# Block attention without TensorE transposes: weights summed by the exponentials, normalized on GpSimd, turned by VectorE in 32x32 blocks

## The chip, the cores and the metric

One Trainium2 chip, eight cores. The 32768 token rows are split evenly, so each core computes 4096 rows and the same program runs on all eight without exchange. The metric is the device time in microseconds of the slowest core, as the median of several runs.

## The reference

One layer, attention and then a gated feed-forward part, each between a layer norm of its input and a layer norm of its output, with a residual add. The attention is unusual: it runs over the 16 heads of one token, not over tokens. The rotary step turns queries and keys of a token by the same angles and so leaves their products as they are.

```python
def attn(x):
    q = x @ Wq + bq                                  # B, T, H=16, Dh=64
    kv = (x @ Wdown + bdown) @ Wup + bup             # k, v per head
    q, k = apply_rope(q), apply_rope(k)
    att = jnp.einsum('bthd,btgd->bthg', q, k) / jnp.sqrt(64.)
    att = jax.nn.softmax(att, axis=-1)               # 16 x 16 per token
    out = jnp.einsum('bthg,btgd->bthd', att, v)
    return out.reshape(B, T, D) @ Wout + bout

def ffn(x):                                          # 1024 -> 3072 -> 1024
    h = jax.nn.silu(x @ wg.T) * (x @ wu.T)           # int weights / 127
    return h @ wd.T

x = x + _layernorm(attn(_layernorm(x)))
x = x + _layernorm(ffn(_layernorm(x)))
```

## The kernel before, in words

A core works in two parts. The attention part goes over 8 tiles of 512 tokens; the feed-forward part goes over the same 8 tiles again, with its own weights in the place of the first ones. All five engines run programs written out by hand, and semaphores tie them together. Nothing schedules them: the order of an engine's instructions is the order in which its program is written.

**Groups.** The 16 x 16 products of one token would leave TensorE nearly empty. So 8 tokens x 16 heads form a group of 128 rows. `scores` multiplies the group's queries with its keys, 128 x 128, and eight extra rows of the operands (the mask rows, `qp[64:72]`, `kk[64:72]`) push every product between different tokens to -1e30, which the exponential turns into zero. A tile has 64 groups. Four of them fill one PSUM bank and are a *slot*; a tile has 16 slots, and two slots are an *output step* o.

**Slots.** Every engine's program loops over the slots n. In slot n TensorE issues the scores of slot n + 1, a part of the dense work, then either `turn` (odd slots) or `attend` (even slots), then more dense work. `dense(T, s, part, ...)` is the table that spreads the dense work (norm transposes `xp`, `latent`, `keys`, `queries`, `values` of the next tile, `wout` of this one and the one before) over the 16 slots; all engines use the same table, so the reader of a PSUM bank meets its writer's order.

**One output step before.** VectorE takes the negated row maxima (`rowmax`, L1025), ScalarE writes `exp` of four groups in bf16 to `P` (L872). TensorE turns eight groups by an identity matmul (`turn`, L681), VectorE copies them from PSUM to `PT` (`turned`, L1034). `attend` multiplies with V: `vz` holds V of 64 columns between 64 columns of zeros, so that one matmul per head parity fills both halves of the output partitions (L695, L697). Two more matmuls of 512 columns with ones (L703, L704) give the sum of each row, spread over all partitions. ScalarE makes the reciprocal as exp(-ln) (`over_z`, L883, L885), VectorE multiplies the unnormalized output with it into `aoT` (`output`, L1046), and `wout` (L647, the bias as two rows, and L649) reads `aoT`.

**PSUM.** Banks 0 and 1 hold scores, 2 the turned weights, 3 the output, 4 the sums. The last three (5 to 7) are a ring for all dense results. `RING` lists the order in which results take its places; `free_ring` makes TensorE wait until the result three places before has been read.

**V.** `values` are written with tokens in partitions. SP's program (`turn_v`) stores half a tile to HBM and loads it back with (head, token) in partitions, in 16 DMAs, one per head (L317).

**GpSimd** computes the roots for the norms (`root`, L463, L465, L467), scales the projected rows (L485), adds the residual (L489), stores x1 (L491) and casts the feed-forward weights by DMA (`cast`, L477), one seventh in each of the first seven tiles.

## Time and profile before

| | us |
|---|---|
| median of 3 runs (1657.82 to 1884.25) | 1660.09 |
| the profiled execution | 1663.65 |
| its span on the slowest core (core 5; the eight cores: 1637.7 to 1662.1) | 1662.1 |
| TensorE busy | 1525.2 |
| VectorE busy | 696.4 |
| ScalarE busy | 586.2 |
| GpSimd busy | 281.6 |

The profile's page cuts the span into 40 slices, and each digit is the busy share of an engine in tenths. `PEclk` is the granted TensorE clock in tenths of the full 2.4 GHz:

```profile
PE   3678898898888868999999999999999999999997
DVE  5566677777677644223223223223223223323112
ACT  3465676777666753211211211211211211211111
POOL 1113434434334334001001001000000001001001
PEclk9798999999999989999999999999999999999999
```

The first 16 slices are the start and the attention part, in which all engines have work; the rest is the feed-forward part, in which TensorE is full. Columns of the views in the section of rows below: a stretch in us, its length, then for each engine busy us and (instructions), the mean granted clock, the share of the DMA engines' time and GB/s; for waits "engine line <- releaser: us in total, times, longest us"; in a timeline start us, duration us, engine, line, instruction; for groups of instructions "count | busy us, mean ns of one | idle us before them". PEld is TensorE's weight load.

### The profile page before, as it was taken

How to read it: one execution, taken by the hardware profiler on the slowest of the kernel's cores; microseconds unless marked ns; L12 is line 12 of the kernel's file. 1: busy time of each engine (PE TensorE's matmuls, PEld its weight loads, DVE VectorE, ACT ScalarE, POOL GpSimd, SP SyncE). 2: the span in 40 equal slices, each digit the busy share in tenths (PEclk: the TensorE clock that was granted, in tenths of full speed). 3: DMA queues.
4: the chain of work that ended last, by engine and by line, in shares of the span. 5: the costliest groups of instructions: out<-in, count | busy, mean ns of one | idle time of the engine just before them, and what ended most of it. 6: DMA issues, size and time to landing. Idle time of an engine off the chain costs nothing.

```text
span 1662.1 us, 25959 instructions; the slowest of 8 cores (1637.7 to 1662.1 us)
## 1 busy us (share of the span) xinstructions
PE 1525.2 (92%) x8800; PEld 731.0 (44%) x8800; DVE 696.4 (42%) x1096; ACT 586.2 (35%) x1178; POOL 281.6 (17%) x507
## 2 busy tenths in 40 slices
PE   3678898898888868999999999999999999999997
PEld 1244454444444434444444444444444444444443
DVE  5566677777677644223223223223223223323112
ACT  3465676777666753211211211211211211211111
POOL 1113434434334334001001001000000001001001
PEclk9798999999999989999999999999999999999999
DMA  8775657677685778502102102102102102101001
GB/s 248 125 117 157 135 170 155 162 158 148 176 159 155 141 230 294 214 26 89 38 15 101 39 14 102 38 13 102 39 14 89 41 24 78 49 1 66 36 1 64
DMA packets 114477, 167.20 MB, mean 101 GB/s; under 512 B 72045, under 2 KB 73069, under 8 KB 113646
## 3 DMA queue, kind: packets, MB, share of 16 engines
q1 hardware_dynamic: 107694, 127.79, 24.4%
q0 software_dynamic: 6656, 37.75, 12.3%
q8 instruction: 75, 1.23, 0.3%
q14 instruction: 52, 0.43, 0.1%
HBM read 144.55 MB, written 60.82 MB: 124 GB/s over the span
## 4 chain that ended last, share of the span: by engine, by line
PE 74%; DMA 6%; DVE 6%; SPq 4%; issue 4%; POOL 3%; ACT 2%; DVEq 0%; POOLq 0%; ACTq 0%
PE ps L769 20%; PE ps L749 20%; PE ps L783 20%; SPq L317 4%; PE ps L649 3%; PE ps L616 3%; DMA v_d<-arena 2%; DMA arena<-x 2%; DVE stat L948 1%; DMA arena<-wq_r 1%; DVE stat L949 1%; PE ps L632 1%; PE ps L592 1%; POOL arena L489 1%; DVE arena L998 1%
## 5 line engine op out<-in xcount | busy, mean ns | idle before, releaser
L769 PE MATMUL ps<-arena 128*128 128x512 bf16 x1536 | 362.8, 379 | 2.0 <-DVE arena L980 2.0
L783 PE MATMUL ps<-arena 128*128 128x512 bf16 x1536 | 362.8, 379 | 0.0
L749 PE MATMUL ps<-arena 128*128 128x512 bf16 x1536 | 335.1, 379 | 0.0
L1118 DVE SCALAR_TENSOR_TENSOR arena<-ps,arena 128x512 bf16<-128x512 f32 x192 | 132.7, 691 | 449.3 <-PE ps L783 449.0
L935 ACT ACTIVATE arena<-ps 128x512 bf16<-128x512 f32 x192 | 114.4, 597 | 473.1 <-PE ps L769 473.1
L463 POOL TENSOR_SCALAR stat<-stat 128x1 f32<-128x1 f32 x128 | 29.0, 227 | 1238.0 <-DVE stat L952 1235.5
L769 PEld LDWEIGHTS ps<-arena 128*128 128x128 bf16 x1536 | 150.2, 98 | 183.2 <-issue 2.2
L783 PEld LDWEIGHTS ps<-arena 128*128 128x128 bf16 x1536 | 150.3, 98 | 181.2
L749 PEld LDWEIGHTS ps<-arena 128*128 128x128 bf16 x1536 | 149.7, 98 | 177.9
L872 ACT ACTIVATE arena<-ps,ngmax 128x128 bf16<-128x128 f32 x512 | 145.5, 370 | 67.3 <-DVE ngmax L1025 67.3
L925 ACT ACTIVATE arena<-arena,stat 128x1024 f32<-128x1024 f32 x32 | 36.8, 1149 | 352.7 <-POOL stat L467 352.7
L616 PE MATMUL ps<-arena 128*128 128x512 bf16 x512 | 131.4, 405 | 28.8 <-ACT arena L834 19.8
L649 PE MATMUL ps<-arena 128*128 128x512 bf16 x512 | 127.7, 395 | 0.0
L1025 DVE TENSOR_REDUCE ngmax<-ps 128x4 f32<-128x512 f32 x128 | 87.8, 686 | 41.7 <-PE ps L669 39.5
L948 DVE BATCH_NORM_STATS2 stat<-ps 128x6 f32<-128x512 f32 x32 | 22.4, 699 | 181.6 <-PE ps L749 181.6
L616 PEld LDWEIGHTS ps<-arena 128*128 128x128 bf16 x512 | 50.0, 102 | 87.2 <-issue 44.0
L948 DVE BATCH_NORM_STATS2 stat<-arena 128x6 f32<-128x512 f32 x96 | 66.2, 689 | 43.1 <-DMA arena<-x 35.1
L489 POOL TENSOR_TENSOR arena<-arena 128x1024 f32<-128x1024 f32 x32 | 75.2, 2350 | 43.9 <-DMA arena<-x 38.2
L1101 DVE SCALAR_TENSOR_TENSOR arena<-ps,stat,arena 128x1024 f32<-128x1024 f32 x32 | 41.1, 1284 | 94.5 <-ACT arena L925 94.5
L465 POOL TENSOR_TENSOR stat<-stat,mhalf 128x1 f32<-128x1 f32 x128 | 72.9, 569 | 19.0
L649 PEld LDWEIGHTS ps<-arena 128*128 128x128 bf16 x512 | 46.2, 100 | 64.6 <-issue 22.3
L998 DVE TENSOR_SCALAR arena<-ps,c_bqs 64x512 bf16<-64x512 f32 x64 | 48.1, 755 | 56.6 <-PE ps L616 55.6
(68 smaller groups left out, 1389.7 us busy)
## 6 DMA issues: line engine op xcount, KB each, us to landing
arena<-x SPq DMA_DIRECT2D x64, 512.0 KB, 5.9
arena<-x_d SPq DMA_DIRECT2D x64, 512.0 KB, 4.3
x_d<-arena POOLq DMA_DIRECT2D x32, 512.0 KB, 4.7
y<-arena SPq DMA_DIRECT2D x32, 512.0 KB, 2.6
v_d<-arena SPq DMA_DIRECT2D x16, 512.0 KB, 6.5
arena<-v_d SPq DMA_DIRECT2D x256, 32.0 KB
arena<-wg_b SPq DMA_DIRECT2D x3, 2048.0 KB, 16.9
arena<-wu_b SPq DMA_DIRECT2D x3, 2048.0 KB, 17.9
```

The lines of the kernel that those rows point to most:

```text
L465: e.tensor_tensor(s4[:, 14:15], s4[:, 13:14], mhalf, ALU.pow).then_inc(g_pow, 1)
L489: e.tensor_tensor(xr[:, n % 3, :], xr[:, n % 3, :], xm[:, n % 2, :], ALU.add).then_inc(g_x1, 1)
L616: mm = e.matmul(ps[:, b, :], wq[:, k, c * 128:(c + 1) * 128], xT[:, k, :], start=(k == 0), stop=(k == 7))
L649: mm = e.matmul(ps[:, b, :], aoT[:, c, s * 128:(s + 1) * 128], wo[:, c, half * 512:(half + 1) * 512], start=False, stop=(c == 7))
L749: mm = e.matmul(ps[:, b, :], hb[:, k, s * 128:(s + 1) * 128], wd[:, k, half * 512:(half + 1) * 512], start=(k == 0), stop=(k == 23))
L769: mm = e.matmul(ps[:, m % 2, :], wg[:, m // 8, k, m % 8 * 128:(m % 8 + 1) * 128], xT2[:, k, :], start=(k == 0), stop=(k == 7))
L783: mm = e.matmul(ps[:, 2 + m % 2, :], wu[:, m // 8, k, m % 8 * 128:(m % 8 + 1) * 128], xT2[:, k, :], start=(k == 0), stop=(k == 7))
L872: ex = e.activation(P[:, n % 4, g, :], ps[:, B_S + n % 2, g * 128:(g + 1) * 128], AF.Exp, bias=ngmax[:, j:j + 1])
L935: e.activation(hb[:, m, :], ps[:, m % 2, :], AF.Silu, scale=QSCALE).then_inc(a_silu, 1)
L948: e.bn_stats(s4[:, 0:6], first)
L1025: e.tensor_reduce(ngmax[:, 4 * i:4 * i + 4], ps[:, B_S + n % 2, :].rearrange("p (g e) -> p g e", g=4), AX.X, ALU.max, negate=True).then_in ...
L1118: e.scalar_tensor_tensor(hb[:, m, :], ps[:, 2 + m % 2, :], QSCALE, hb[:, m, :], ALU.mult, ALU.mult).then_inc(v_h, 1)
```

## The change

- **Order of rows in a group.** Queries and keys were written head-major (`heads`, runs of 8 tokens); now a group's row is token * 16 + head (`head`, single elements 16 apart). A token's 16 x 16 block then lies inside a 32 x 32 block on the diagonal, and the mask is made to fit (`token = arange // 16`).
- **Sums.** The exponential writes fp32 and gives its row sum (`accum_out=zsum`). The matmuls with ones, `over_z` with Ln and Exp, and PSUM bank 4 go. VectorE takes the reciprocal of four sums, GpSimd multiplies `P` by it into bf16 `Pn` (`weights`).
- **Turn.** VectorE transposes `Pn` to `PT` in 32x32 blocks, SBUF to SBUF. The identity matmuls, the copy and PSUM bank 2 go.
- **Weighting.** `attend` works on one slot instead of two, with V of 64 columns without zeros. For each group two matmuls write the lower and the upper 64 output partitions. It runs in slot n for scores of slot n - 3; these were issued in slot n - 4.
- **Output.** ScalarE copies the finished output to `aoT` (`output`); two banks (6, 7) take turns. The ring has four banks (2 to 5) and a new order, the dense table too; `wout` 4 to 7 move into the next tile, `values` 4 to 7 into the tile before.
- **Moved.** The scaling of the projected rows goes from GpSimd to ScalarE (`normw`). GpSimd's program goes slot by slot.
- **V** comes back in one DMA per half tile, (token, head) in partitions. The constant load of ones and the zeroing of `vz` go.
- **End.** The last four slots are weighted after the loop, between `wout`, the first transposes of the feed-forward part and its first matmuls.

```diff
-RING = ("xp2", "xp3", "v4", "v5", "v6", "v7", "lat0", "lat1", "wo6", "wo7", "k0", "q0", "k1", "k2", "q1", "k3",
...
+RING = ("none", "wo4", "xp2", "xp3", "wo5", "lat0", "q0", "lat1", "q1", "wo6", "k0", "wo7", "k1", "k2", "q2", "k3",
...
+RING_BANKS = 4
...
-        B_S, B_T, B_O, B_Z, B_RING = 0, 2, 3, 4, 5
+        B_S, B_RING, B_O = 0, 2, 6
...
-                for g in range(H):
-                    p0 = (g % 2) * 64 + (g // 2) * 8
-                    src = v_d.rearrange("(j t) (g d) -> g t j d", t=8, g=H)[g, :, 32 * half:32 * half + 32, :]
...
-                    e.dma_start(dst, src).then_inc(s_vz, 16)
+                src = v_d.rearrange("(j t) (g d) -> (t g) j d", t=8, g=H)[:, 32 * half:32 * (half + 1), :]
+                e.dma_start(vz[:, 32 * half:32 * (half + 1), :], src).then_inc(s_vz, 16)
...
+            def weights(n):
+
+                i = n % NQ
+                e.wait_ge(v_rz, n + 1)
+                if n >= 4:
+                    e.wait_ge(v_pt, n - 3)
+                e.tensor_tensor(Pn[:, n % 4, :].rearrange("p (g e) -> p g e", g=4), P[:, n % 4, :, :],
+                                rz[:, 4 * i:4 * i + 4].unsqueeze(2).broadcast_to([128, 4, 128]),
+                                ALU.mult).then_inc(g_pn, 1)
...
+            for n in range(SLOTS * TILES):
+                T, s = divmod(n, SLOTS)
+                weights(n)
+                if s % 4 == 0:
+                    ln1(T + 2, s // 4)
+                elif s % 4 == 1:
+                    add_x1(*divmod(4 * T + s // 4 - 3, 4))
+                elif s % 4 == 2:
+                    rootw(*divmod(4 * T + s // 4 - 2, 4))
+                if s == 3 and T < NCAST:
                     cast(T)
...
-                for g in range(8):
-                    j = 8 * o + g
-                    e.matmul(ps[:, B_O, g * 64:(g + 1) * 64], vz[:, 64 + 128 * j:192 + 128 * j],
-                             PT[:, n % 2, g, 0, :], start=True, stop=False)
-                    mm = e.matmul(ps[:, B_O, g * 64:(g + 1) * 64], vz[:, 128 * j:128 * j + 128],
-                                  PT[:, n % 2, g, 1, :], start=False, stop=True)
+                turned = PT[:, n % 4, :].rearrange("p (g e r) -> p g e r", g=4, r=2)
+                for g in range(4):
+                    col = (i % 2) * 256 + g * 64
+                    for r in range(2):
+                        mm = e.matmul(ps[64 * r:64 * r + 64, B_O + n // 2 % 2, col:col + 64], vz[:, 4 * i + g, :],
+                                      turned[:, g, :, r], start=True, stop=True)
                 mm.then_inc(p_av, 1)
...
-                e.activation(heads(kk[t % 2][0:64, :, 0, :], c), by_group(ps[0:64, ring_bank("k", c, t), :]),
+                e.activation(head(kk[t % 2][0:64, :], 2 * c), ps[0:64, ring_bank("k", c, t), :],
...
                     ex = e.activation(P[:, n % 4, g, :], ps[:, B_S + n % 2, g * 128:(g + 1) * 128], AF.Exp,
-                                      bias=ngmax[:, j:j + 1])
+                                      bias=ngmax[:, j:j + 1], accum_out=zsum[:, j:j + 1])
...
+                e.copy(aoT[:, :, o * 64:(o + 1) * 64], ps[:, B_O + n % 2, :].rearrange("p (n c) -> p c n", c=8)).then_inc(a_o, 1)
...
+            def over_z(n):
+                if not 0 <= n < NQ * TILES:
+                    return
+                i = n % NQ
+                e.wait_ge(a_exp, n + 1)
+                e.reciprocal(rz[:, 4 * i:4 * i + 4], zsum[:, 4 * i:4 * i + 4]).then_inc(v_rz, 1)
...
+                e.wait_ge(g_pn, n + 1)
+                if n >= 4:
+                    e.wait_ge(p_av, n - 3)
+                e.transpose(PT[:, n % 4, :], Pn[:, n % 4, :]).then_inc(v_pt, 1)
```

The order of TensorE's instructions, two slots in the middle of a tile, before (L681 turns, L605 keys, L669 scores, L616 queries, then the weighting and the sums; 16 rows of L695 and L697 in turn):

```order
L681 MATMUL ps<-c_ident,arena 128x128 x8
L605 MATMUL ps<-arena 128x512 x2
L669 MATMUL ps<-arena 128x128 x4
L616 MATMUL ps<-arena 128x512 x8
L695 MATMUL ps<-arena 128x64
L697 MATMUL ps<-arena 128x64
...
L703 MATMUL ps<-arena,c_ones 128x512
L704 MATMUL ps<-arena,c_ones 128x512
```

And after (L692 the weighting, L609 keys, L673 scores, L653 with L651 the output projection):

```order
L692 MATMUL ps<-arena 64x64 x8
L609 MATMUL ps<-arena 128x512 x2
L673 MATMUL ps<-arena 128x128 x4
L651 MATMUL ps<-arena,c_two 128x512
L653 MATMUL ps<-arena 128x512 x8
L692 MATMUL ps<-arena 64x64 x8
L609 MATMUL ps<-arena 128x512 x2
```

The turns and the sums are gone, and eight matmuls with 64 output partitions stand once in every slot, between instructions that use all 128.

ScalarE's order at such a place, before (L872 exponentials, L883 and L885 the reciprocal, L807 the first norm, L834 keys, L862 the projection's copy):

```order
L872 ACTIVATE arena<-ps,ngmax 128x128 x4
L883 ACTIVATE arena<-ps 128x512
L885 ACTIVATE arena<-arena 128x512
L807 ACTIVATE arena<-arena,stat 128x1024
L834 ACTIVATE arena<-ps,c_bias 64x64x8
L862 COPY arena<-ps 128x512
```

And after (L861 exponentials with their sums, L873 the output, L881 the scaling of projected rows, L823 keys, L832 queries, L851 the projection's copy):

```order
L832 ACTIVATE arena<-ps,c_bqs 64x512
L861 ACTIVATE arena,zsum<-ps,ngmax 128x128 x4
L881 ACTIVATE arena<-arena,stat 128x1024
L823 ACTIVATE arena<-ps,c_bias 64x512 x2
L851 COPY arena<-ps 128x512
L861 ACTIVATE arena,zsum<-ps,ngmax 128x128 x4
L823 ACTIVATE arena<-ps,c_bias 64x512
L873 CAST arena<-ps 128x8x64
```

The reciprocal has left this engine; an output copy every second slot and a scaling every fourth have come.

## Rows read from the trace of the kernel before

**Rows 1.** Busy time of the engines by stretch, core 5 (columns: see above)

```profile
core 5: us, PE busy (x) PEld busy (x) DVE busy (x) ACT busy (x) POOL busy (x), PEclk, DMA share, GB/s
79.00:574.00 495.00, 426.56 (x3391) 224.99 (x3391) 343.21 (x551) 331.68 (x787) 174.57 (x257) 0.96 0.68 153
153.00:429.00 276.00, 243.57 (x1968) 129.33 (x1968) 198.82 (x321) 192.99 (x456) 105.70 (x157) 0.99 0.70 160
574.00:641.00 67.00, 48.48 (x421) 26.24 (x421) 32.74 (x57) 37.13 (x100) 20.04 (x27) 0.87 0.78 250
641.00:1662.00 1021.00, 1011.53 (x4850) 464.91 (x4850) 279.67 (x437) 184.62 (x255) 76.69 (x194) 1.00 0.16 58
```

**Rows 2.** Waits of TensorE, 153 to 429 us (four tiles), the longest sums

```profile
PE ps L616 <- ACT arena L834: 12.1, 4, 3.1
PE ps L647 <- DVE arena L1046: 9.9, 8, 1.4
PE ps L580 <- DVE arena L975: 4.5, 4, 1.2
```

**Rows 3.** Timeline of TensorE's matmuls, 302 to 310 us

```profile
302.46 0.61 PE L681 MATMUL ps<-c_ident,arena 128*128 128x128 bf16 x8
302.91 1.89 PE L592 MATMUL ps<-arena 128*128 128x512 bf16 x8
304.64 0.39 PE L669 MATMUL ps<-arena 72*128 72x128 bf16 x4
304.86 1.89 PE L592 MATMUL ps<-arena 128*128 128x512 bf16 x8
306.59 0.19 PE L695 MATMUL ps<-arena 128*128 128x64 bf16 x1
...
307.06 0.38 PE L703 MATMUL ps<-arena,c_ones 128*128 128x512 bf16 x1
307.27 0.38 PE L704 MATMUL ps<-arena,c_ones 128*128 128x512 bf16 x1
307.59 0.39 PE L647 MATMUL ps<-arena,c_two 33*128 33x512 bf16 x1
307.90 1.90 PE L649 MATMUL ps<-arena 128*128 128x512 bf16 x8
```

**Rows 4.** Groups of instructions by line, 153 to 429 us

```profile
L872 ACT ACTIVATE arena<-ps,ngmax 128x128 bf16<-128x128 f32 x256 | 72.9, 369 | 27.5 <-DVE ngmax L1025 27.5
L489 POOL TENSOR_TENSOR arena<-arena 128x1024 f32<-128x1024 f32 x17 | 40.0, 2351 | 4.5 <-POOL arena L485 3.4 <-DMA arena<-x 1.2
L1034 DVE COPY arena<-ps 128x1024 bf16<-128x1024 bf16 x32 | 22.0, 687 | 5.4 <-PE ps L681 4.9
L1046 DVE TENSOR_TENSOR arena<-ps,arena 128x512 bf16<-128x512 f32 x32 | 21.9, 685 | 17.9 <-ACT arena L885 17.9
L834 ACT ACTIVATE arena<-ps,c_bias 64x512 bf16<-64x512 f32 x32 | 21.2, 675 | 0.0
L885 ACT ACTIVATE arena<-arena 128x512 f32<-128x512 f32 x32 | 20.2, 631 | 3.2 <-ACT arena L883 0.4
L807 ACT ACTIVATE arena<-arena,stat 128x1024 bf16<-128x1024 f32 x16 | 19.8, 1236 | 8.4 <-POOL stat L467 8.4
L883 ACT ACTIVATE arena<-ps 128x512 f32<-128x512 f32 x32 | 19.4, 605 | 0.4
L862 ACT COPY arena<-ps 128x512 f32<-128x512 f32 x32 | 18.1, 579 | 18.7 <-PE ps L649 18.7
L695 PEld LDWEIGHTS ps<-arena 128*128 128x128 bf16 x256 | 17.8, 99 | 3.6 <-issue 0.5
L952 DVE BATCH_NORM_AGGREGATE stat<-stat 128x2 f32<-128x12 f32 x32 | 6.7, 209 | 3.7 <-DVE stat L949 0.5
L825 ACT ACTIVATE arena<-ps,c_bias 128x512 bf16<-128x512 f32 x8 | 5.5, 689 | 7.1 <-PE ps L592 7.1
```

**Rows 5.** SP's V loads in the timeline; TensorE's waits, 79 to 153 and 574 to 641

```profile
308.38 9.56 SPq L317 DMA_DIRECT2D arena<-v_d  x16
...
PE ps L695 <- DMA arena<-v_d: 9.0, 1, 9.0
...
PE ps L695 <- DMA arena<-v_d: 5.3, 1, 5.3
```

More of the change, by code:

```diff
@@ L189, in build_program @@
         a_wdn, a_wk, a_wv, a_wq, v_wq = (sem(n) for n in ("a_wdn", "a_wk", "a_wv", "a_wq", "v_wq"))
-        a_exp, a_lnz, a_rz, a_wo = (sem("a_" + n) for n in ("exp", "lnz", "rz", "wo"))
+        a_exp, a_o, a_wo, a_wn = (sem("a_" + n) for n in ("exp", "o", "wo", "wn"))
         a_xn2, a_silu, a_yb = sem("a_xn2"), sem("a_silu"), sem("a_yb")
@@ L231, in dense @@
                     xp(1, 1)
+                    for i in range(4, 8):
+                        values(0, i)
             elif part == 0:
+                if s in (0, 1):
+                    wout(T - 1, s + 4)
+                elif s in (2, 3):
+                    lat(T + 1, s - 2)
+                elif s in (4, 5):
+                    wout(T - 1, s + 2)
+                elif s in (6, 7):
+                    queries(T + 1, s - 4)
+                elif s in (8, 9):
+                    wout(T, s - 8)
+                elif s in (10, 11):
+                    queries(T + 1, s - 6)
+                elif s in (12, 13):
+                    wout(T, s - 10)
+                elif s == 14:
+                    queries(T + 1, 7)
+                else:
+                    values(T + 1, 4)
+                    values(T + 1, 5)
+            else:
                 if s == 0:
@@ L563, in free_ring @@
                 order = RING_FIRST if T == -1 else RING
-                n = order.index(name) - 3
+                n = order.index(name) - RING_BANKS
                 while T >= -2:
@@ L570, in free_ring @@
                         break
-                    n -= 3
-                return B_RING + order.index(name) % 3
+                    n -= RING_BANKS
+                return B_RING + order.index(name) % RING_BANKS
             def xp(t, s):
@@ L669, in scores, with attend @@
                     mm = e.matmul(ps[:, B_S + n % 2, g * 128:(g + 1) * 128],
[L670 to L671 removed]
+                                  qp[t % 2][0:72, j * 128:(j + 1) * 128], kk[t % 2][0:72, j * 128:(j + 1) * 128],
+                                  start=True, stop=True)
                 mm.then_inc(p_s, 1)
[L674 to L675 removed]
+            def attend(n):
+                if not 0 <= n < NQ * TILES:
@@ L751, in down @@
                 mm.then_inc(p_dn, 1)
-            wout(TILES - 1, 5)
-            turn(NO * TILES - 1)
+            attend(NQ * TILES - 4)
+            wout(TILES - 1, 4)
+            attend(NQ * TILES - 3)
             xp2(0, 0)
             xp2(0, 1)
-            attend(NO * TILES - 1)
+            wout(TILES - 1, 5)
+            attend(NQ * TILES - 2)
             xp2(0, 2)
@@ L772, in pe_program @@
                     if u == 0 and m == 0:
+                        attend(NQ * TILES - 1)
+                        e.wait_ge(a_wo, 8 * TILES - 2)
+                    elif u == 0 and m == 1:
                         wout(TILES - 1, 6)
                         wout(TILES - 1, 7)
+                        e.wait_ge(a_wo, 8 * TILES - 1)
                     if u == 0 and m % 8 == 0:
@@ L899, in act_program @@
             e.copy(wv, wv_f).then_inc(a_wv, 1)
-            for n in range(-SLOTS, SLOTS * TILES + 1):
+            for n in range(-SLOTS, SLOTS * TILES):
                 T, s = divmod(n, SLOTS)
@@ L926, in less_mean @@
                              bias=stat[:, LN3, s, 15:16]).then_inc(a_yb, 1)
-            wout(TILES - 1, 6)
-            wout(TILES - 1, 7)
-            e.wait_ge(p_z, NO * TILES)
+            wout(TILES - 1, 4)
+            output(NO * TILES - 2)
+            wout(TILES - 1, 5)
             for u in range(TILES):
@@ L935, in act_program @@
                     e.activation(hb[:, m, :], ps[:, m % 2, :], AF.Silu, scale=QSCALE).then_inc(a_silu, 1)
+                    if u == 0 and m == 0:
+                        output(NO * TILES - 1)
+                    elif u == 0 and m == 1:
+                        wout(TILES - 1, 6)
+                        wout(TILES - 1, 7)
+                    elif u == 0 and m in (2, 3):
+                        normw(TILES - 1, m)
                     if more and m % 5 == 4:
@@ L1103, in result @@
                                        ALU.add).then_inc(v_y, 1)
-            xp2(0, 0)
-            xp2(0, 1)
+            turned(NQ * TILES - 1)
+            for s in range(SUB):
+                xp2(0, s)
             projected(TILES - 1, 2)
-            xp2(0, 2)
-            xp2(0, 3)
-            output(NO * TILES - 1)
-            projected(TILES - 1, 3)
             for u in range(TILES):
```

267 lines of the change are left out of this document (97 added, 170 removed), and 2 rows, old and new, of the table _off.

## The prediction

> **What bounds the kernel now.** Read first the busy time by stretch [rows 1]. The feed-forward part, from 641 us on, keeps TensorE busy for 1011.5 of 1021 us and is not touched. The attention part runs from the first scores at 79 us to 574 us for seven of its eight tiles, and to 641 us for the last tile with the passage into the feed-forward part. In the four steadiest tiles (153 to 429 us, 69.0 us each) no engine is full: per tile TensorE is busy 60.9 us, VectorE 49.7, ScalarE 48.2, GpSimd 26.4. Then read who TensorE waits for there [rows 2]: the three longest sums are 26.5 us, 6.6 us per tile, all on a bank of the three-bank ring that ScalarE or VectorE has not read yet, or on the output multiply L1046. So a tile is TensorE's work, 69.0 - 6.6 = 62.4 us, plus waits. The change can win on both, and can lose where it loads ScalarE and VectorE.
>
> **TensorE, per tile.** Costs are distances between starts in the timeline [rows 3], since matmuls overlap. Eight turns L681 take 0.45 us (302.46 to 302.91); 16 weighting matmuls L695/L697 take 0.47 (306.59 to 307.06), 0.029 each; the two summing matmuls L703 and L704 0.42. Eight such sets go: 3.6 + 3.8 + 3.4 = 10.8 us, which leaves 51.6. In their place stand 128 matmuls of 64 weight columns and 64 moving columns that write one half of the output partitions each. No row has this form. The lower bound is the 0.029 of L695. The upper bound is one weight load that nothing hides, 0.099, PEld's row of L695 [rows 4]. I take 0.055, the distance of the 128-column turns (0.45 / 8): the weights are a half-wide block and the moving operand is read with a step of two. That is 7.0 us (3.7 to 12.7). Second, a switch of the shape in which the array is used costs time: before L647 (33 rows of weights) the distance is 0.32 instead of the 0.21 between L703 and L704, and behind it 0.31. So 0.1 us is lost on each side, and scores to L592 (304.64 to 304.86, four at 0.055) show no loss. The new matmuls are the only ones 64 columns wide, once per slot, so 16 x 2 x 0.1 = 3.2 us per tile. TensorE then works 51.6 + 7.0 + 3.2 = 61.8 us (58.5 to 67.5): 2048 moved columns go per pair of slots, and almost nothing is won here.
> The Trainium skill speaks against expecting more: "TensorEngine Tiling (Array Packing)", Key Properties and Restrictions, says that a change of tiling mode drains TensorE and that column tiling excludes the fast weight load. "TensorE: Matmul & The Clock Gate", LDWEIGHTS, gives columns / 1.2 ns, an estimate of 53 ns for 64 columns. The trace agrees on the drain (0.1 us a side); by the page alone the 128 matmuls would be 6.8 us, by L695's row 3.7.
>
> **VectorE, per tile.** Eight copies L1034 (0.687) and eight multiplies L1046 (0.685) go, -11.0. Sixteen block transposes of 128x512 come; every 512-column row here takes 0.69, so 11.0 (5.5 if two elements pass at once, as in L1034's 1024 columns in 0.687; 22.0 at twice the price). Sixteen reciprocals of four columns at 0.209, the smallest row (L952), are 3.3 [rows 4]. 49.7 becomes 53.0 (47.5 to 64.0).
>
> **ScalarE, per tile.** Ln and Exp over the sums (L883, L885: 0.605 + 0.631, eight times) go, -9.9. Eight output copies come at 0.579 (as L862) = 4.6, and four scalings of 128x1024, moved from GpSimd, at 1.236 (as L807) = 4.9. Without the sums it stands at 47.8. The 64 exps now also give their row sum. No row shows that. Bounds: nothing, or a second instruction as dear as an exp itself, 0.369. I take 0.209, again the smallest instruction: 13.4 us, so ScalarE is at 61.2 (47.8 to 71.4). It becomes the second engine at the limit.
>
> **GpSimd and the queues.** Sixteen multiplies of 128x512 at half of L489's 2.351 add 18.9: at most 45.3 of a tile of 65. They stand in order with the roots and the x1 adds, but a slot's weights are needed by VectorE one slot later and by TensorE three later, so an add of 2.35 us in front is covered; without that cover VectorE would be late by up to 2.35 us in four slots. The V load is now one DMA per half instead of 16. The 16 hold SP's queue for 9.56 us [rows 5], and TensorE waited for them twice, 9.0 us in the first tile and 5.3 in the last. Both waits should go. The dropped constant load and the dropped zeroing of vz lie in the start, where TensorE waits for weights: counted at nothing.
>
> **Waits.** Of the 6.6 us, 2.5 per tile (L647 behind L1046) lose their cause: the output is copied a slot before wout asks. 3.0 (L616 behind L834) and 1.1 (L580 behind L975) come of three banks, now four. What is late next is ScalarE: an odd slot holds an output copy (0.58), a norm (1.24), four exps with their sums (4 x (0.369 + 0.209) = 2.3) and a copy or two, 4.7 us and more against a mean slot of 64.8 / 16 = 4.05, and two engines near 61.5 cannot always be in step. I leave 3.0. A tile is 61.8 + 3.0 = 64.8 us.
>
> **Sum.** From 79 to 574 us: now 495, which is 7 x 69.0 + 12, 9.0 of the 12 being the DMA wait. Then 7 x 64.8 + 3 = 456.6: -38.4. The last stretch is 67 us with TensorE busy 48.5 and ScalarE 37.1. After, TensorE has 48 and ScalarE 37.1 - 9.9 + 4.6 + 4.9 + 13.4 = 50.1. The DMA wait of 5.3 goes, the short waits between slots shrink, but the last weights now pass through four engines before the final matmuls: I take 59, -8. The rest: 0. Together -46.4 on a span of 1662.1, 1615.7. The profiled execution took 1663.65 us, 3.6 more than the median 1660.09, so the median becomes **1613**.
>
> **The rivals.**
> 1. Row sums nearly free and narrow matmuls at 0.029: TensorE at 58.5, a tile near 61. 7 x 3.8 + 6 less: 1580. For it: weight loads are hidden in every row now. Against it: half-wide blocks have no row. Chance 0.12.
> 2. The waits don't shrink: with three engines between 53 and 62 of a tile the ring still stalls 6.6 us. 7 x 3.6 + 3 more: 1641, a change that does its work and shows little. For it: ScalarE rises by 13 us. Against: one bank more, V load fixed. Chance 0.17.
> 3. The stepped writes are slow. Keys and queries now write single elements 16 apart, where they wrote runs of eight; L834 with runs of eight (0.675) costs no more than L825's contiguous write [rows 4]. If the streaming part doubled, by the difference of L807 and L825 (1.236 - 0.689 = 0.547 for 512 columns), 16 writes add 8.8 us to ScalarE: 70.0 + 3.0 = 73.0 a tile. 7 x 8.2 + 5 more: 1675. VectorE would take the same on its halves and stay below. Chance 0.11.
> The Trainium skill gives this rival its ground: "SBUF — State Buffer", the note on cachelines under Door 1, has 16-byte lines of which at least two hits each are needed for full rate; a step of 16 bf16 has one. The trace has no write of this form.
> 4. Slower: the row sums. If each costs 0.369, ScalarE has 71.4 us, and with the old 6.6 of waits a tile is 78.0. 7 x 13.2 + 10 in the last tile: 1715. From 0.33 per exp on, with those waits, the kernel is over 2% slower. For it: nothing may overlap a read of a sum. Against: the smallest instructions of VectorE take 0.209. Chance 0.09.
>
> **How the numbers follow.** My own case has 0.48, from 1590 to 1635; 0.03 is left for a slowdown that I don't name. About 2% is what a measurement of this kernel can tell from no change: below 1627 or above 1693. Below: most of my case (0.42), rival 1, a little of 2: 0.56. Above: rival 4, the unnamed, a corner of 3: 0.13. Between: 0.31. The range 1575 to 1690 leaves out rival 4 and the far side of rival 1.
>
> **What would show it.** Right: a tile of 63 to 67 us between first scores; the new attend matmuls 0.05 to 0.06 us apart with 0.1 lost on each side; exps with a second row of about 0.2 us and ScalarE above 85% of a tile; no wait of TensorE for v_d; transposes at 0.69. Wrong: narrow matmuls at 0.03 or 0.1; ScalarE below 75%; keys and queries above 1.1 us; TensorE waiting for transposes (GpSimd late); a granted clock that falls in the steady tiles (0.99 now), since a TensorE with less to do could drop to the lower level, as in the last stretch (0.87).

## The result, and the profile after

| | us |
|---|---|
| median after, 4 executions (1773.39 to 1991.84) | 1842.28 |
| median before, taken beside them | 1658.95 |
| ratio after to before, 95% interval | 1.070 (1.067 to 1.073) |
| profiled execution after: span of the slowest core (core 7; the eight: 1761.8 to 1771.8) | 1771.8 |
| TensorE busy | 1559.9 |
| VectorE busy | 912.5 |
| ScalarE busy | 826.4 |
| GpSimd busy | 375.5 |

The kernel is 7% slower, where 2.8% faster was forecast. Two of the four executions after ran in a disturbed state of the chip; this ratio and those below are over undisturbed ones (1773.39 and 1774.62 us after). The page after, in 40 slices:

```profile
PE   3578787878787868899999999999999999999997
DVE  4889899898989897522231322322322322322212
ACT  4888989898989898621021121121121120220111
PEclk9677878788888787799999999999999999999999
```

VectorE and ScalarE stand at 8 and 9 through the whole attention part, where they had 5 to 7, and the granted clock is at 7 and 8 there, where it was at 9. In the next view the second line is four steady tile lengths, as in [rows 1]; the third goes from the first scores to the first scores of the last tile, the fourth from there to the feed-forward part:

```profile
core 7: us, PE busy (x) PEld busy (x) DVE busy (x) ACT busy (x) POOL busy (x), PEclk, DMA share, GB/s
178.10:523.00 344.90, 267.73 (x1653) 110.48 (x1651) 310.72 (x385) 312.35 (x698) 153.74 (x205) 0.82 0.62 128
87.50:685.60 598.10, 460.41 (x2816) 190.60 (x2817) 539.01 (x662) 539.38 (x1204) 254.81 (x340) 0.82 0.61 124
685.60:747.60 62.00, 51.12 (x349) 21.94 (x350) 34.74 (x72) 41.06 (x161) 37.10 (x43) 0.73 0.87 270
```

A tile takes 344.9 / 4 = 86.2 us instead of 69.0. VectorE is busy for 77.7 of it and ScalarE for 78.1, both 90%. The spans differ by 110 us. Seven tiles take 598 us instead of 495 (103 more), the first scores come at 87.5 us instead of 79 (8 more), the last stretch takes 62 us instead of 67, and the feed-forward part 1024 instead of 1021. Groups by line in these four tiles, which answer to [rows 4]:

```profile
L861 ACT ACTIVATE arena<-ps,ngmax 128x128 f32<-128x128 f32 x257 | 96.3, 415 | 8.0 <-DVE ngmax L1031 8.0
L832 ACT ACTIVATE arena<-ps,c_bqs 64x512 bf16<-64x512 f32 x32 | 80.8, 2525 | 0.0
L1004 DVE TENSOR_SCALAR arena<-ps,c_bqs 64x512 bf16<-64x512 f32 x32 | 78.0, 2439 | 9.7 <-PE ps L620 8.8
L823 ACT ACTIVATE arena<-ps,c_bias 64x512 bf16<-64x512 f32 x32 | 77.8, 2575 | 0.0
L995 DVE TENSOR_SCALAR arena<-ps,c_bias 64x512 bf16<-64x512 f32 x32 | 76.3, 2478 | 0.8
L481 POOL TENSOR_TENSOR arena<-arena,rz 128x512 bf16<-128x512 f32 x64 | 66.5, 1039 | 131.4 <-DVE rz L1039 130.9
L861 ACT ACTIVATION_READ_ACCUMULATOR arena<-ps,ngmax 128x1 f32 x257 | 58.7, 235 | 0.0
L1049 DVE STREAM_TRANSPOSE arena<-arena 128x512 bf16<-128x512 bf16 x64 | 45.3, 708 | 1.7
L1039 DVE RECIPROCAL rz<-zsum 128x4 f32<-128x4 f32 x64 | 8.8, 138 | 0.8 <-ACT arena L861 0.8
```

The four lines that write keys and queries take 2.44 to 2.58 us each. L834, the ScalarE keys of before, took 0.675 [rows 4]. Their count has not changed, only the step of their output. TensorE waits for them:

```profile
PE ps L620 <- ACT arena L823: 23.8, 11, 3.2
PE ps L673 <- ACT arena L832: 16.9, 4, 4.6
PE ps L651 <- ACT arena L873: 9.8, 4, 2.5
PE ps L673 <- ACT arena L861: 9.2, 13, 1.0
PE ps L609 <- ACT arena L832: 8.1, 8, 1.6
```

TensorE is idle for 77 us of these four tiles (344.9 - 267.7), where it was idle for 32 of 276 before [rows 1]. Nearly all of it now ends with ScalarE's keys, queries or what is queued behind them. The new weighting itself is cheap. TensorE's matmuls in a timeline of the same kernel:

```profile
306.70 3.17 PE L653 MATMUL ps<-arena 128*128 128x512 bf16 x8
309.80 0.32 PE L692 MATMUL ps<-arena 128*64 128x64 bf16 x8
310.04 0.60 PE L609 MATMUL ps<-arena 128*128 128x512 bf16 x2
```

The eight narrow matmuls of a slot move the next start by 0.24 us (309.80 to 310.04).

### The profile page after: what moved, and what is told of

It reads as the page before. It is cut to its first block, busy times and chain, and to the rows that moved or that the text cites. A ratio compares the mean times of both kernels' runs of the same rounds, so it can differ in the third digit from the quotient of the medians.

```text
span 1771.8 us, 25287 instructions; the slowest of 8 cores (1761.8 to 1771.8 us)
## 1 busy us (share of the span) xinstructions
PE 1559.9 (88%) x8160; PEld 691.0 (39%) x8160; DVE 912.5 (51%) x1223; ACT 826.4 (47%) x1658; POOL 375.5 (21%) x603
## 4 chain that ended last, share of the span: by engine, by line
PE 75%; ACT 8%; DVE 6%; issue 6%; DMA 2%; SPq 1%; POOL 1%; ACTq 0%; DVEq 0%; POOLq 0%
PE ps L735 19%; PE ps L772 17%; PE ps L757 17%; PE ps L653 6%; PE ps L620 5%; ACT arena L861 3%; ACT arena L823 3%; PE ps L636 2%; DVE arena L995 2%; PE ps L596 2%; PE ps L673 1%; ACT arena L832 1%; PE ps L692 1%; DVE arena L1004 1%; PE ps L651 1%
## 5 line engine op out<-in xcount | busy, mean ns | idle before, releaser
L772 PE MATMUL ps<-arena 128*128 128x512 bf16 x1536 | 362.9, 379 | 2.8 <-DVE arena L1112 2.8
L757 PE MATMUL ps<-arena 128*128 128x512 bf16 x1536 | 362.8, 379 | 1.2 <-DVE arena L986 1.2
L735 PE MATMUL ps<-arena 128*128 128x512 bf16 x1536 | 335.1, 379 | 0.0
L772 PEld LDWEIGHTS ps<-arena 128*128 128x128 bf16 x1536 | 150.1, 98 | 184.1 <-issue 3.2
L757 PEld LDWEIGHTS ps<-arena 128*128 128x128 bf16 x1536 | 150.2, 98 | 182.5 <-issue 1.8
L735 PEld LDWEIGHTS ps<-arena 128*128 128x128 bf16 x1536 | 149.7, 98 | 177.9
L861 ACT ACTIVATE arena<-ps,ngmax 128x128 f32<-128x128 f32 x512 | 191.4, 418 | 21.7 <-DVE ngmax L1031 21.7
L481 POOL TENSOR_TENSOR arena<-arena,rz 128x512 bf16<-128x512 f32 x128 | 133.1, 1040 | 267.9 <-DVE rz L1039 267.0
L620 PE MATMUL ps<-arena 128*128 128x512 bf16 x512 | 144.4, 435 | 47.2 <-ACT arena L823 40.6
L1004 DVE TENSOR_SCALAR arena<-ps,c_bqs 64x512 bf16<-64x512 f32 x64 | 154.4, 2441 | 19.3 <-PE ps L620 17.6
L832 ACT ACTIVATE arena<-ps,c_bqs 64x512 bf16<-64x512 f32 x64 | 160.3, 2546 | 1.0 <-PE ps L620 1.0
L653 PE MATMUL ps<-arena 128*128 128x512 bf16 x512 | 156.1, 460 | 0.0
L823 ACT ACTIVATE arena<-ps,c_bias 64x512 bf16<-64x512 f32 x64 | 155.5, 2612 | 1.1 <-PE ps L609 1.1
L995 DVE TENSOR_SCALAR arena<-ps,c_bias 64x512 bf16<-64x512 f32 x64 | 152.2, 2492 | 6.6 <-PE ps L609 5.2
L861 ACT ACTIVATION_READ_ACCUMULATOR arena<-ps,ngmax 128x1 f32 x512 | 118.2, 240 | 0.0
L673 PE MATMUL ps<-arena 72*128 72x128 bf16 x512 | 55.5, 237 | 62.3 <-ACT arena L832 39.1
L1031 DVE TENSOR_REDUCE ngmax<-ps 128x4 f32<-128x512 f32 x128 | 87.5, 684 | 25.1 <-PE ps L673 23.1
```

The lines of the kernel that those rows point to most:

```text
L481: e.tensor_tensor(Pn[:, n % 4, :].rearrange("p (g e) -> p g e", g=4), P[:, n % 4, :, :], rz[:, 4 * i:4 * i + 4].unsqueeze(2).broadcast_to( ...
L620: mm = e.matmul(ps[:, b, :], wq[:, k, c * 128:(c + 1) * 128], xT[:, k, :], start=(k == 0), stop=(k == 7))
L653: mm = e.matmul(ps[:, b, :], aoT[:, c, s * 128:(s + 1) * 128], wo[:, c, half * 512:(half + 1) * 512], start=False, stop=(c == 7))
L735: mm = e.matmul(ps[:, b, :], hb[:, k, s * 128:(s + 1) * 128], wd[:, k, half * 512:(half + 1) * 512], start=(k == 0), stop=(k == 23))
L757: mm = e.matmul(ps[:, m % 2, :], wg[:, m // 8, k, m % 8 * 128:(m % 8 + 1) * 128], xT2[:, k, :], start=(k == 0), stop=(k == 7))
L772: mm = e.matmul(ps[:, 2 + m % 2, :], wu[:, m // 8, k, m % 8 * 128:(m % 8 + 1) * 128], xT2[:, k, :], start=(k == 0), stop=(k == 7))
```

## The experiments

Ratios are to the kernel before, run on the same chip in turn, with 95% intervals.

### Are the writes enough?

`e1_before_stepped`: the kernel before, with only the stepped writes and the mask of the new order.

```diff
-e.activation(heads(kk[t % 2][0:64, :, 0, :], c), by_group(ps[0:64, ring_bank("k", c, t), :]), ...
+e.activation(head(kk[t % 2], 2 * c), ps[0:64, ring_bank("k", c, t), :], ...
```

> The kernel before, with one part of the change alone: queries and keys are written one element in sixteen (token * 16 + head), and the mask fits them. Nothing else is changed, so that the weighting mixes heads and the output is not the reference's. Theory A (the stepped writes are the cause): each of the 16 writes per tile and engine goes from 0.68 to 0.76 us to about 2.4 to 2.6, ScalarE and VectorE are both above 75 us per tile, a tile takes 78 us or more instead of 69 to 71, and the time is 1720 to 1780. Theory B (the row sums, the block transposes or the narrow matmuls are the cause): writes change little, 1655 to 1670.

Measured: 1812.57 us, ratio 1.090 (1.086 to 1.093). Its groups from 160 to 440 us:

```profile
L843 ACT ACTIVATE arena<-ps,c_bqs 64x512 bf16<-64x512 f32 x26 | 64.9, 2552 | 5.3 <-PE ps L616 5.3
L998 DVE TENSOR_SCALAR arena<-ps,c_bqs 64x512 bf16<-64x512 f32 x26 | 62.6, 2409 | 11.4 <-PE ps L616 11.0
```

The writes alone cost more than the whole change lost. Why they cost the kernel before more (a tile takes about 92 us, and TensorE waits longest, 28.5 us in four tiles, for the output multiply L1046) was not pursued. `e2_after_runs` is the opposite: the changed kernel with runs of eight and the old mask.

```diff
-e.activation(head(kk[t % 2][0:64, :], 2 * c), ps[0:64, ring_bank("k", c, t), :], ...
+e.activation(heads(kk[t % 2][0:64, :], 2 * c), by_group(ps[0:64, ring_bank("k", c, t), :]), ...
```

> The changed kernel with queries and keys written in runs of eight again (the order of before and its mask), all else as changed. The 32x32 turn then does not carry every product, so the output is not the reference's. Theory A: the writes fall to 0.68 and 0.76 us, ScalarE and VectorE to 50 to 60 us per tile, a tile to 61 to 66 us, 1590 to 1620 in all. Theory B: stays above 1740.

Measured: 1642.70 us, ratio 0.988 (0.985 to 0.991); the writes are back at 0.754 (VectorE) and 0.69 (ScalarE). The first scores are back at 77 to 80 us too. So the writes cost 8 to 9% in either kernel, and the rest of the change is a gain of 1.2%.

### Own price, or two engines in each other's way?

In `e3b_only_vector_stepped` and `e3c_only_scalar_stepped` one engine writes its half of the heads in steps of one element and the other in runs.

> The changed kernel in which only VectorE writes its half of queries and keys one element in sixteen, in its own half of the region, and ScalarE writes runs of eight in the other half (the products are not the reference's). Own price: VectorE 2.4 us, ScalarE 0.68. Mutual hindrance (both wrote into the same 32 bytes at the same time): VectorE well below 2.4, 0.8 to 1.3 us.

> The mirror image: only ScalarE writes one element in sixteen, VectorE in runs of eight. Own price: ScalarE 2.5 us, VectorE 0.76. Mutual hindrance: ScalarE 0.7 to 1.3 us.

Measured in one execution each: 1761.5 us with VectorE stepped and 1748.1 us with ScalarE stepped. The writes of queries in the first, then in the second:

```profile
L1016 DVE TENSOR_SCALAR arena<-ps,c_bqs 64x512 bf16<-64x512 f32 x27 | 64.9, 2403 | 9.5 <-PE ps L632 8.8
L844 ACT ACTIVATE arena<-ps,c_bqs 64x512 bf16<-64x512 f32 x26 | 17.9, 688 | 1.0 <-PE ps L632 0.9
...
L844 ACT ACTIVATE arena<-ps,c_bqs 64x512 bf16<-64x512 f32 x27 | 69.7, 2583 | 0.0
L1016 DVE TENSOR_SCALAR arena<-ps,c_bqs 64x512 bf16<-64x512 f32 x26 | 19.6, 755 | 39.2 <-PE ps L632 39.1
```

Each engine pays by itself. Either alone loses most of what both lose (1773), because the stepped engine then fills the tile (from 180 to 520 us VectorE is busy 90% in the first, ScalarE 95% in the second): relieving one engine would have helped little.

### What is it about the write?

`e6_pairs` does the whole computation. A group's row is now pair * 32 + head * 2 + token in the pair, so a write has runs of two bf16, 4 bytes, which start 64 bytes apart. The mask and the output copy follow, and V is loaded back in eight DMAs per half tile, since its partitions have no single stride any more.

```diff
-return ap.rearrange("p (n h) -> p n h", h=H)[:, :, h]
+return ap.rearrange("p (m h t) -> p m h t", h=H, t=2)[:, :, h, :]
...
-token = np.arange(128) // 16
+token = np.arange(128) // 32 * 2 + np.arange(128) % 2
```

> The changed kernel with another order in a group: row = pair of tokens * 32 + head * 2 + token of the pair, so that queries and keys are written in runs of two elements (4 bytes), 64 bytes apart. Both tokens of a pair still lie in one 32x32 block, so the function is the reference's. V comes back in 8 DMAs per half tile. If the price of a stepped write goes by the number of separate places written, the writes take about half of 2.4 us, 1.2 to 1.4, and the kernel 1640 to 1680. If it is paid only where a write is narrower than 4 bytes, they take 0.7 to 0.8 us and the kernel is at 1600 to 1645, like the one with runs of eight. If each place costs as much as before per element, 2.4 us and 1770.

Measured: 1657.90 us, ratio 0.997 (0.995 to 0.999). Core 4, 160 to 440 us:

```profile
L999 DVE TENSOR_SCALAR arena<-ps,c_bias 64x512 bf16<-64x512 f32 x36 | 26.4, 755 | 1.7 <-PE ps L613 1.0
L836 ACT ACTIVATE arena<-ps,c_bqs 64x512 bf16<-64x512 f32 x35 | 24.6, 703 | 2.9 <-PE ps L624 2.9
```

Runs of 4 bytes cost what runs of 16 bytes cost. Single elements of 2 bytes cost over three times as much. The expectation by the number of separate places (1.2 to 1.4 us for half as many) is refuted, and pieces 64 bytes apart are as fast as those before. That single 2-byte elements are slow at every distance was not tried; here they stood 32 bytes apart. What separates this kernel (0.997) from `e2_after_runs` (0.988) was not isolated either; it brings V back in eight DMAs where that one has one. The Trainium skill, "SBUF — State Buffer", Specifications (TRN2), puts the limit at two hits on a 16-byte cacheline. Here a line gets one 4-byte piece (two elements, if each counts as a hit) at full speed. Counted by elements, page and trace agree; counted by separate pieces, they do not.

`e7_tensor_reads_stepped` moves the step to the reader: keys and queries in runs of eight, TensorE reads both operands of the scores with a step of 8 elements (the output is not the reference's).

> The kernel of runs of eight in which TensorE reads both operands of the scores with a step of 8 elements (16 bytes) instead of contiguous; the products mix groups and are not the reference's. If TensorE pays for a step as the writers do, the four scores of a slot are 0.15 us or more apart instead of 0.055; if its reads are free of it, 0.055 stays and the layout could be left to TensorE's reads.

Measured: 1657.3 us in one execution. Four scores L682 hold TensorE for 1.02 us (303.32 to 304.34) where they hold it for 0.33 in another version (216.91 to 217.24, shown below). The step costs there too; with one operand stepped alone it was not tried.

### Row sums

`e5_runs_no_sums` is e2 without `accum_out`, with sums set to one (the normalization is left out).

> The kernel of runs of eight, in which the exponentials give no row sums: the sums are a constant one, so that the weights are not normalized. If the row sums load ScalarE enough to set the tile, it is 10 us or more faster than the same kernel with sums; if TensorE sets it (my step that both stand near 61 us), within 10 us.

Measured: 1639.69 us, ratio 0.984 (0.980 to 0.988), which overlaps e2's 0.988. Exps follow each other every 0.250 us without the sum and every 0.343 with it, so a sum costs 0.093 of ScalarE's time, although its own row says 0.21 (0.235 in the changed kernel). At 64 a tile it is 6.0 us, hidden here.

### Why the mended kernel gained only 0.3%

In e6 the cores' spans lie between 1616.2 and 1659.3, and VectorE's statistics wait for x: 63.9 us on core 5 between 80 and 640 us, where before had 20.5. `e8_x_first` puts each x load in SP's queue ahead of the V transfer or the residual load, in the first five tiles.

```diff
+load_xin(T + 2, 2)
 turn_v(T, 1)
-load_xr(T, 0)
-load_xin(T + 2, 2)
 load_xin(T + 2, 3)
+load_xr(T, 0)
```

> Edit on top of the version with pairs: only the order of loads in SP's queue is changed, in tiles 0 to 4. Each x load stands ahead of the V transfer or of the residual load (load_xr) that it stood behind; no work is left out. What is open: that version has the writes at their old price (0.755 and 0.70 us) and is still only 0.3% faster than before, where the prediction had 2.8%. In its trace VectorE's statistics wait for x loads (37.7 us in all on core 4, 60.3 on core 3, the longest 12.3 and 16.3), SP waits 144 to 153 us in load_xr for a store of x1, and TensorE waits 15 to 31 us for VectorE's queries. Theory A, late x loads hold VectorE and through it TensorE: the wait of the statistics for x falls below 10 us on every core, TensorE's wait for VectorE's keys and queries to under half, the slowest cores' tile of 66 to 70 us comes near the 63.5 of the fastest, and the time is 1600 to 1635, a ratio of 0.965 to 0.985. Rival B, the engines' own sums bind (TensorE 62, ScalarE near 60 of a tile): the x wait goes but others take its place, and the ratio stays at 0.990 to 1.000. Rival C, the transfers themselves are slow (eight cores on one memory): the x wait stays above 25 us although the loads are issued earlier, ratio 0.990 to 1.005.

Measured: 1669.05 us, ratio 1.005 (1.003 to 1.007). The wait for x went, and one for V came. Core 1: waits, and SP's row in the timeline.

```profile
PE ps L707 <- DMA arena<-v_d: 49.9, 6, 14.0
DVE stat L969 <- DMA arena<-x: 15.1, 1, 15.1
```

```profile
317.23 28.21 SPq L320 DMA_DIRECT2D arena<-v_d  x8
```

Eight loads that take 5 to 6 us elsewhere hold the queue for 28.2, and on this core for 26 to 34 us once in each of five tiles. Two further runs tried the V transfer itself, with four stores and one load:

> The x_first version, with V brought back by one load per half tile instead of eight: the store (four parts now instead of one) writes the scratch in the order (pair of tokens, head, token), so that the load's 128 partitions stand at one stride. No work is left out. What x_first showed: the statistics' wait for x left (one case of 15 us on core 1, 60 us before on core 3), but the weighting now waits for V, 33 to 50 us in five or six times on every core, and the eight loads hold SP's queue for 6.4, 26.4 and 28.2 us in turn, since they queue behind x loads. Theory A, the eight loads are what makes order matter: with one load SP is held for 0.4 us, the wait for V falls below 10 us and the wait for x stays below 15 us, and the time is 1600 to 1635, ratio 0.965 to 0.985. Rival B, the transfers themselves are late (bytes in front of V in the queue): the wait for V stays above 25 us, ratio 0.995 to 1.01. Rival C, four stores of 128-byte runs cost as much as the eight loads saved: store to landing goes from 4.7 us to above 10, ratio 0.990 to 1.005.

> The same V transfer (four stores, one load), but with the old order of SP's loads, as in the version with pairs (ratio 0.997). It tells the gain of the single load from that of the order. Theory A, the eight loads delay the x loads behind them: the statistics' wait for x falls from 28 to 64 us a core to under 25, ratio 0.980 to 0.990, like the head-major version with one load (0.988). Rival B, the x loads are late because SP waits in load_xr for the x1 store, which comes three sub-tiles later since the change: the wait for x stays above 28 us on most cores, ratio 0.990 to 1.000.

Measured: 1.003 (1.001 to 1.006) with x first and 1.004 (1.001 to 1.006) in the old order. The single load was no cure: now one x load held SP's queue for 24.0 us. What the long holds have in common is GpSimd's casts just ahead: in e8 at 315 us and the V loads at 317, in e10 at 308, the V load at 312 and the held x load at 316. So in `e12_cast_later` (e6) and `e13_x_first_cast_later` (e8) only their slot changes:

```diff
-if s == 3 and T < NCAST:
+if s == 6 and T < NCAST:
```

> The version with pairs (ratio 0.997), with one edit: GpSimd issues the three casts of feed-forward weights in slot 6 of a tile, not in slot 3. No work is left out. What is open is why the three loads' orders (0.997, 1.005, 1.003, 1.004) only trade one wait for another. In their traces every long hold of SP's queue (24 to 34 us) begins within 25 us behind the casts: with x first it is the eight V loads (28.2 us from 317 us on, casts at 315) or one x load (24.0 from 316 on, casts at 308); in the version with pairs the x loads (7.6 us from 298.5 on) go out beside the casts at 298 on core 4, but on core 5 the V loads (12.3) and load_xr (10.6) stand between casts at 316 and the x loads, which come at 334. Theory A, the casts (2.6 MB in 27 us) hold whatever SP issues behind them, and slot 3 is where x is needed: in slot 6, about 12 us later, the x loads are out before. The statistics' wait for x falls from 44 to 77 us on a core to under 25, the cores' spans come together (now 1616 to 1659), and the time is 1600 to 1635, ratio 0.965 to 0.985. Rival B, x is late because load_xr waits for the x1 store ahead of it: the wait stays above 40 us on the slow cores and the ratio at 0.990 to 1.000. Rival C, the casts now hold the V store and loads of slot 12: TensorE waits 20 us or more for V, ratio 0.990 to 1.01.

> The x_first version (eight V loads, ratio 1.005) with the same edit, casts in slot 6 instead of slot 3. No work is left out. Theory A, casts hold what is issued behind them: the second half's V loads (slot 4) are then out before them, TensorE's wait for V falls from 33 to 50 us to under 15, SP's longest hold in these loads from 28 to under 10, ratio 0.965 to 0.990. Rival B, V is late by its own chain (store, wait for it to land, eight loads behind an x load): the wait for V stays above 25 us, ratio 1.000 to 1.010.

Measured: e12 1641.58 us, ratio 0.988 (0.986 to 0.990); e13 1626.08 us, ratio **0.977** (0.974 to 0.980), the best of all, with the whole computation. In e12 the waits for x stay at 39 to 53 us on every core (28 to 64 in e6 by the same count), so there the old order of loads binds as well, as its rival said. The later casts alone give 0.9%, the order alone loses 0.8%, and both together give 2.0%. Five tiles of e13's fastest core, 1, and its TensorE and SP in the timeline:

```profile
142.80:442.90 300.10, 277.59 (x2063) 128.58 (x2061) 253.66 (x477) 262.40 (x872) 191.83 (x252) 0.98 0.79 184
```

```profile
216.22 0.32 PE L707 MATMUL ps<-arena 128*64 128x64 bf16 x8
216.47 0.60 PE L624 MATMUL ps<-arena 128*128 128x512 bf16 x2
216.91 0.39 PE L688 MATMUL ps<-arena 72*128 72x128 bf16 x4
217.24 0.39 PE L666 MATMUL ps<-arena,c_two 33*128 33x512 bf16 x1
...
220.84 6.54 SPq L320 DMA_DIRECT2D arena<-v_d  x8
...
228.40 0.61 POOL L488 DMA_DIRECT2D wg_b<-wg_r  x1
```

V's loads are out in 6.5 us, before the casts.

### Whose fault was the casts' place?

The change had moved them. Before, they stood behind an x1 add, 34 us into a tile of 69 (slot 8); after, in slot 3. `e16_before_casts_early` makes that move alone in the kernel before:

```diff
+if 0 <= T < NCAST:
+    e.wait_ge(p_T, 8 * T + 1)
+    cast(T)
 if T >= 1:
     add_x1(T - 1, 3)
-if 0 <= T < NCAST:
-    e.wait_ge(p_T, 8 * T + 1)
-    cast(T)
```

> The kernel before, with the three casts of a tile issued ahead of the last x1 add of the tile before instead of behind it, as soon as the first turn of the tile is done. No work is left out. In before's trace the casts go out at 256.5 us, 34 us behind the tile's start at 222.8 (slot 8); in the changed kernel they stand in slot 3. So the change moved them by about five slots, which the prediction costed at nothing. Theory A, that move is what makes x (or V) late: here too the loads behind the casts are held, the statistics' wait for x rises from 6 to 23 us on a core to over 35, and the ratio is 1.005 to 1.020. Rival B, the move alone costs nothing and it takes the other parts of the change: wait below 25 us, ratio 0.997 to 1.004.

Measured: 1699.41 us, ratio **1.022** (1.020 to 1.024), above the range that was expected. Core 0: SP's and GpSimd's rows, then waits.

```profile
250.63 33.59 SPq L317 DMA_DIRECT2D arena<-v_d  x16
...
253.55 0.59 POOL L477 DMA_DIRECT2D wg_b<-wg_r  x1 [0.21 <-issue]
```

```profile
DVE stat L948 <- DMA arena<-x: 55.5, 6, 12.4
POOL arena L489 <- DMA arena<-x: 53.1, 7, 11.0
PE ps L695 <- DMA arena<-v_d: 33.2, 7, 8.3
```

The 16 V loads that took 9.56 us [rows 5] take 33.59 when the casts go out 3 us into them, and x, V and the residual rows are all late behind them.

`e17_x_first_cast_slot8` (e8, casts in slot 8) and `e15_x_first_v_one_cast_later` (e10, casts in slot 6) show how sharp the place is and whether the number of V loads matters:

> x_first with eight V loads and the casts in slot 8, where they stood before the change (34 us behind a tile's start). No work is left out. It restores the old place of the casts and shows how sharp the place is: slot 3 gave 1.005, slot 6 gave 0.977. Theory A, whatever SP issues in the 27 us behind the casts is held; from slot 8 that is the V turn of slot 12 and the x load of slot 10: wait for V 5 to 25 us, ratio 0.970 to 0.985. Rival B, these V loads come too late for the next tile's first weighting: wait for V over 30 us, ratio 0.990 to 1.005.

> x_first with V in four stores and one load, ratio 1.003, with the casts in slot 6 instead of slot 3. No work is left out. Against the same with eight V loads (0.977) it tells what the number of V loads is worth once the casts are out of the way. Theory A, the eight loads hold SP for 5 to 6 us a half tile, the one for 0.4 but its four stores for 5: no difference, ratio 0.970 to 0.985, V wait within 10 us of that version's 4.5 to 22. Rival B, the 128-byte runs of the store cost bandwidth: ratio 0.985 to 1.000.

Measured: e17 0.988 (0.986 to 0.990), with 22.8 to 40.4 us of waiting for V on every core, so that slot 8, the old place, is worse than slot 6; e15 0.977 (0.972 to 0.982), the same as e13, so that the number of V loads does not show.

`e14_before_x_first` gives the kernel before the new order of loads, casts where they were:

> The kernel before, with the order of loads of x_first in SP's queue (tiles 0 to 4), casts where they are. No work is left out. It tells whether the gain of the last version (0.977) is a gain of the order that the kernel before could have as well. In before's trace the statistics wait 6 to 23 us for x on a core, where the changed kernel with pairs had 44 to 77. Theory A, the gain belongs to the change and the order only takes away a wait that the change brought: ratio 0.993 to 1.003. Rival B, the order is worth the same here: ratio 0.975 to 0.990.

Measured: 1742.24 us, ratio 1.048 (1.046 to 1.050), which neither expectation had. On core 4 the wait of the statistics for x is gone (3.0 us), but:

```profile
POOL arena L500 <- DMA arena<-x: 88.7, 6, 18.5
PE ps L641 <- ACT arena L864: 77.0, 7, 18.9
```

GpSimd's residual add waits for rows whose load now stands behind x. The kernel before needs them in the same tile, the changed one three sub-tiles later, which is the likely reason that the order is a gain only together with the change; no run moves the adds alone.

## Why the prediction was wrong

**The step that failed first** is the writes of keys and queries, costed at nothing in the sum and named only as rival 3. The mechanism of that rival was right and its size was not: it took +0.547 us a write, from the streaming part of a contiguous row, and gave 73.0 us a tile; the writes cost 1.7 us more on VectorE and 1.9 on ScalarE, 16 of them on each, and the tile is 86.2. The prediction also let VectorE "stay below"; it is as full as ScalarE (77.7 and 78.1). And it priced only the tiles: the first scores, where the sum has no change, come 8 us late, and with runs of eight they do not. A bound was missing: no row had the form, so the price had no upper end from the trace, and 0.547 was an assumed doubling of a cost that need not scale that way.

**The second failed step** is in "GpSimd and the queues": it prices the multiplies and the V load, but GpSimd's program "slot by slot" also moved the casts' DMAs from slot 8 to slot 3, and nothing was charged for that. Alone it costs the kernel before 2.2% (e16), and from e8 to e13 taking it away gives 2.8%. It is not what made the changed kernel slow: there TensorE has no wait for V on any core, and VectorE's statistics wait for x for 0.7 us on one core and not at all on the others, probably because its slow tiles leave the loads time.

**The other steps** can be read in e13, where both are mended. They came out like this, per tile of its core 1, the fastest (60.0 us):

- TensorE 61.8 was forecast; busy is 55.5. Of the 6.3 too many, 4.8 are the narrow matmuls. A slot's eight take 0.25 us (216.22 to 216.47), and 0.09 is lost ahead of them (0.309 instead of 0.216 from the last full matmul). That is 0.34 and 5.4 a tile, not 10.2. Matmuls for the lower and the upper half start mostly 0 to 5 ns apart in the single records: each pair runs side by side, which the prediction priced as one after the other. The other 1.5 is in the floor: 69.0 - 6.6 = 62.4 counts only the three longest waits, where TensorE was idle for 8.1 us a tile and busy for 60.9 [rows 1]. With both put right, 60.9 - 10.8 + 5.4 = 55.5.
- VectorE 53.0; busy 50.7. Transposes at 0.709, forecast at 0.69; reciprocals 0.138 instead of 0.209.
- ScalarE 61.2; busy 52.5. Row sums cost 0.093, not 0.209.
- GpSimd 45.3 at most; busy 38.4, weights at 1.04 instead of 1.18.
- Waits 3.0; 60.0 - 55.5 = 4.5 here. On core 3, the slowest, a tile is 64.8 us in the middle of the attention part, the 64.8 of the forecast, but out of 57.2 busy and 7.6 idle: there the waits have hardly shrunk from the 8.1 of before.
- The waits of TensorE for V in the first and last tile were to vanish with the single load. In the changed kernel they did. In e13, with eight loads a half tile, they are back, 4.5 to 21.8 us a core.
- The granted clock fell in the steady tiles (0.82), as feared under "wrong". TensorE waited for other engines there. In e13's tiles, where it is busy 92% of the time, 0.98 is granted, so the new mix of instructions does not lower it by itself. That the waits do is the likely reading. What the lower clock adds to the 86.2 us no run separates: TensorE is busy 66.9 us of them instead of 55.5, but still idle for 19.3.

The stretches of core 3, up to the first scores of the last tile and from there to the feed-forward part, and a wait in the second:

```profile
79.40:521.20 441.80, 392.79 (x2817) 179.71 (x2818) 352.20 (x661) 360.67 (x1204) 255.07 (x339) 0.94 0.73 168
521.20:592.30 71.10, 44.88 (x348) 20.09 (x348) 35.34 (x73) 41.47 (x161) 36.28 (x42) 0.78 0.80 255
...
PE ps L707 <- DMA arena<-v_d: 16.0, 2, 12.3
```

The sum had 456.6 and 59 for them. Seven tiles are 15 us shorter than forecast, and the last stretch is 12 longer, 16.0 of its 71 us being the wait for V that was to go. So the mended kernel reaches 0.977, near the forecast 0.972, by errors that offset each other: engines cheaper than forecast, transfers dearer. That nearness is luck.

**The rivals.** Rival 3 is what happened, at three times its price. Of rival 1 both conditions hold in e13: row sums are cheap, and a narrow matmul takes about its 0.029 (0.25 / 8 = 0.031, with the loss behind them in it). Its tile "near 61" is core 1's 60.0; its 1580 was not reached, because of the transfers. Rival 2, waits that do not shrink, describes e13's slowest core, and its 1641 is where e2, e12 and e17 came out (1643, 1642 and 1641 us), but much of their waiting is for x and V and not for the ring alone. Rival 4 did not occur: its price of a row sum was four times too high.

## What to carry to other kernels

When a layout changes, look at the width of the pieces that each engine writes, not only at their number: if a form has no row in the trace, measure it alone before building on it, since nothing bounds it from above. A tile's floor is the engine's busy time; the length less the longest waits is more. A program written anew moves its DMA issues too: list each large transfer with its old and new slot and with what other queues issue in the 30 us behind it. Judge a load order only together with where its data are needed; the order that pays in one version cost 4.8% in another.

## What the runs showed of the hardware

- A write of 64x512 bf16 from PSUM to SBUF in single elements 32 bytes apart takes 2.4 to 2.5 us on VectorE (0.755 in runs of 4 or 16 bytes) and 2.5 to 2.6 on ScalarE (0.68 to 0.71).
- TensorE reading both operands with a step of 16 bytes needs about 1.0 us for four 128-column matmuls instead of 0.33.
- V loads (4096 pieces of 128 bytes) that SP issues beside 2.6 MB of casting DMAs from GpSimd's queue, or the load right behind them, hold SP's queue for 28.2 us (e8), 24.0 (e10) and 33.6 (e16), instead of 0.3 to 0.4 (one load) or 5 to 10 (8 or 16 loads). A single x load is not held so: in e13 one is issued 2 us behind the casts (411.34 behind 409.40) in 0.33 us. That the casts cause the hold is shown by e16 and by e8 against e13; that it is a backlog of small pieces was not tested.
- The row of a row sum (0.21 to 0.24 us) overlaps its neighbours; its cost is what it adds from one exp to the next, 0.093 us.
- Two matmuls of 64 columns that write the lower and the upper 64 output partitions start mostly 0 to 5 ns apart (e13); eight of them take 0.25 us, and 0.09 is lost ahead of them.
